# Relation passes of a graph network: messages rectified and scanned in PSUM, mixed rows kept in the product's bank, rings of four for the third pass's results

### Which function is being tuned?

```python
def _cell(h_in, relv, W, b, src, dst, rel, n_nodes):
    msg = jax.nn.relu(h_in[src] + relv[rel])
    s = jax.ops.segment_sum(msg, dst, num_segments=n_nodes)
    cnt = jax.ops.segment_sum(jnp.ones((src.shape[0],), msg.dtype), dst, num_segments=n_nodes)
    red = s / jnp.maximum(cnt, 1.0)[:, None]
    return red @ W.T + b

h = _cell(h, relvecs[0], lin_w[0], lin_b[0], edge_src, edge_dst, edge_rel, n)
for l in range(1, 3):
    h_prev = h
    _h = jax.nn.relu(_layer_norm(h, ln_w[l - 1], ln_b[l - 1]))
    h = h_prev + _cell(_h, relvecs[l], lin_w[l], lin_b[l], edge_src, edge_dst, edge_rel, n)
h = _layer_norm(h, ln_w[-1], ln_b[-1])
# around it: x = _layernorm(x + h)
```

### What was edited?

The rectified messages no longer go to a tile in SBUF (mT): ScalarE writes them back to the bank they came from, and the scan reads that bank. The mixed rows y no longer go to SBUF: `mix` adds in the product's bank, and the squares, the next bias, the norm and `gamma` read it there. The products have four banks where they had two, the messages four in the first two passes and still two in the third. In the first two passes `next_bias` moves by a round and `norm` works in the bank; `cut` moves the rows to SBUF. In the third, the turned rows and the result rows (nT, res) have rings of four buffers where they had two, and the waits follow.

```diff
@@ -1614,15 +1614,13 @@
         self.G = q.sb("G", [P, 4, KT, D])
         self.Y = 2 if self.last else 4
         self.oh = q.sb("oh", [8, self.Y, BLOCK])
-        self.mT = q.sb("mT", [P, 2, BLOCK])
         self.agT = q.sb("agT", [P, self.Y, BLOCK])
-        self.y = q.sb("y", [P, self.Y, KT, D])
         self.yb = q.sb("yb", [P, 4, KT, D]) if l < 2 else None
         self.prev = q.sb("prev", [P, 4, KT, D]) if l else None
         self.junk = q.sb("junk", [P, KT, D])
         self.ss, self.sd, self.rr = (q.sb(n, [P, 4, KT]) for n in ("ss", "sd", "rr"))
-        self.pt = [q.ps(f"t{j}") for j in range(2)]
-        self.pw = [q.ps(f"w{j}") for j in range(2)]
+        self.pt = [q.ps(f"t{j}") for j in range(2 if self.last else 4)]
+        self.pw = [q.ps(f"w{j}") for j in range(4)]
         self.gin, self.ohin, self.pin = (q.sems(n, 4) for n in ("rows_in", "kinds_in", "before_in"))
         if l < 2:
             self.stored, self.ystored = q.sems("stored", 4), q.sems("y_stored", 4)
@@ -1633,10 +1631,10 @@
             self.parts = kn.end_norm(q)
             self.nrm = self.parts[0]["o"] = q.sb("nrm", [P, 2, KT, D])
             self.gr, self.nm = self.parts[2], self.parts[-1]
-            self.e = kn.end_steps(self.parts, lambda b, k: self.y[:, b.m % self.Y, k, :], self.rr, self.ym, self.rrd, lambda n: kn.slot_at(kn.n0, kn.NP, n), None,
+            self.e = kn.end_steps(self.parts, lambda b, k: self.pw[b.s4][:, k * P:(k + 1) * P], self.rr, self.ym, self.rrd, lambda n: kn.slot_at(kn.n0, kn.NP, n), None,
                                   kn.lw[:, 2, :])
-            self.nT = q.sb("nT", [P, 2, BLOCK])
-            self.res = q.sb("res", [P, 2, KT, D])
+            self.nT = q.sb("nT", [P, 4, BLOCK])
+            self.res = q.sb("res", [P, 4, KT, D])
             self.pn, self.pr = q.ps("nt"), q.ps("r")
             self.tstored, self.rstored = q.sems("turned_stored", 4), q.sems("rows_stored", 4)
             self.gate, self.xb, self.ntr, self.ntk, self.rm, self.rk = (
@@ -1671,11 +1669,11 @@
         def store_nT(b):
             done(sp, self.ntk, b)
             sp.sem_inc(self.gate, 1)
-            sp.dma_start(kn.hTs[0][bass.ds(b.n, 1)].rearrange("b p n -> (b p) n"), self.nT[:, b.s2, :]).then_inc(self.tstored[b.s4], 16)
+            sp.dma_start(kn.hTs[0][bass.ds(b.n, 1)].rearrange("b p n -> (b p) n"), self.nT[:, b.s4, :]).then_inc(self.tstored[b.s4], 16)
 
         def store_rows(b):
             done(sp, self.rk, b)
-            sp.dma_start(kn.slot_at(kn.st[0], kn.NP, b.n), self.res[:, b.s2]).then_inc(self.rstored[b.s4], 16)
+            sp.dma_start(kn.slot_at(kn.st[0], kn.NP, b.n), self.res[:, b.s4]).then_inc(self.rstored[b.s4], 16)
 
         return ([(load, 0)] + ([(load_prev, 2)] if l else []) + ([(load_x, 5), (store_nT, 11), (store_rows, 12)] if self.last else
                                                                [(store_y, 8), (store, 10)]))
@@ -1702,10 +1700,10 @@
         def messages(b):
             landed(pe, self.ohin, b)
             landed(pe, self.gin, b, 0, 16 * KT)
-            done(pe, self.mtk, b, 2)
+            done(pe, self.scn, b, len(self.pt))
             if l == 0:
                 done(pe, self.shd, b)
-            pt = self.pt[b.s2]
+            pt = self.pt[b.m % len(self.pt)]
             pe.matmul(pt[:, :], kn.relv[:, l, :], self.oh[:, b.m % self.Y, :], start=True, stop=False)
             for k in range(KT):
                 share = kn.shares[:, bass.ds(b.n * KT + k, 1), :].rearrange("p o n -> p (o n)")
@@ -1714,9 +1712,9 @@
 
         def product(b):
             done(pe, self.scn, b)
-            done(pe, self.ym, b, 2)
-            for k in range(KT):
-                mm = pe.matmul(self.pw[b.s2][:, k * P:(k + 1) * P], self.agT[:, b.m % self.Y, k * P:(k + 1) * P], kn.Wr[:, l, :], start=True, stop=True)
+            done(pe, self.gr if self.last else self.um, b, 4)
+            for k in range(KT):
+                mm = pe.matmul(self.pw[b.s4][:, k * P:(k + 1) * P], self.agT[:, b.m % self.Y, k * P:(k + 1) * P], kn.Wr[:, l, :], start=True, stop=True)
             mm.then_inc(self.wm, 1)
 
         def turn(b):
@@ -1730,7 +1728,7 @@
             done(pe, self.ntk, b)
             done(pe, self.rk, b, 1)
             for k in range(KT):
-                mm = pe.matmul(self.pr[:, k * P:(k + 1) * P], self.nT[:, b.s2, k * P:(k + 1) * P], kn.Wn[:, 0, :], start=True, stop=True)
+                mm = pe.matmul(self.pr[:, k * P:(k + 1) * P], self.nT[:, b.s4, k * P:(k + 1) * P], kn.Wn[:, 0, :], start=True, stop=True)
             mm.then_inc(self.rm, 1)
 
         return [(product, 3)] + ([(turn, 9), (rows, 10)] if self.last else []) + [(messages, 1)]
@@ -1740,15 +1738,15 @@
 
         def relu(b):
             done(act, self.mtm, b)
-            done(act, self.scn, b, 2)
-            act.activation(self.mT[:, b.s2, :], self.pt[b.s2][:, :], ACT.Relu).then_inc(self.mtk, 1)
+            pt = self.pt[b.m % len(self.pt)]
+            act.activation(pt[:, :], pt[:, :], ACT.Relu).then_inc(self.mtk, 1)
 
         def square(b):
             done(act, self.ym, b)
             done(act, self.sdm, b, 4)
             done(act, self.sq, b, 1)
             for k in range(KT):
-                last = act.activation(self.junk[:, k, :], self.y[:, b.m % self.Y, k, :], ACT.Square, scale=D ** -0.5, accum_out=self.ss[:, b.s4, k:k + 1])
+                last = act.activation(self.junk[:, k, :], self.pw[b.s4][:, k * P:(k + 1) * P], ACT.Square, scale=D ** -0.5, accum_out=self.ss[:, b.s4, k:k + 1])
             last.then_inc(self.sq, 1)
 
         def deviation(b):
@@ -1762,16 +1760,14 @@
 
         def keep_turned(b):
             done(act, self.ntr, b)
-            done(act, self.rm, b, 2)
-            if not isinstance(b.n, int) or b.n >= 2:
-                act.wait_ge(self.tstored[(b.m + 2) % 4], (b.i + (b.m - 2) // 4 + 1) * 16)
-            act.activation(self.nT[:, b.s2, :], self.pn[:, :], ACT.Copy).then_inc(self.ntk, 1)
+            done(act, self.rm, b, 4)
+            landed(act, self.tstored, b, 4)
+            act.activation(self.nT[:, b.s4, :], self.pn[:, :], ACT.Copy).then_inc(self.ntk, 1)
 
         def keep_rows(b):
             done(act, self.rm, b)
-            if not isinstance(b.n, int) or b.n >= 2:
-                act.wait_ge(self.rstored[(b.m + 2) % 4], (b.i + (b.m - 2) // 4 + 1) * 16)
-            act.activation(self.res[:, b.s2].rearrange("p k d -> p (k d)"), self.pr[:, :], ACT.Copy).then_inc(self.rk, 1)
+            landed(act, self.rstored, b, 4)
+            act.activation(self.res[:, b.s4].rearrange("p k d -> p (k d)"), self.pr[:, :], ACT.Copy).then_inc(self.rk, 1)
 
         if self.last:
             return [(deviation, 5), (self.e["deviation2"](act), 7), (keep_turned, 9), (square, 4), (keep_rows, 10), (norm, 8), (relu, 1)]
@@ -1784,7 +1780,7 @@
             done(v, self.mtk, b)
             done(v, self.scn, b, 1)
             done(v, self.wm, b, self.Y)
-            run_scan(v, kn, b, self.agT[:, b.m % self.Y, :], self.agT[:, (b.m - 1) % self.Y, BLOCK - 1:BLOCK], self.mT[:, b.s2, :]).then_inc(self.scn, 1)
+            run_scan(v, kn, b, self.agT[:, b.m % self.Y, :], self.agT[:, (b.m - 1) % self.Y, BLOCK - 1:BLOCK], self.pt[b.m % len(self.pt)][:, :]).then_inc(self.scn, 1)
 
         def spread_shares(b):
             c = bass.ds(b.n * KT, KT)
@@ -1792,20 +1788,20 @@
 
         def mix(b):
             done(v, self.wm, b)
-            done(v, self.sq, b, self.Y)
             if l:
                 landed(v, self.pin, b)
-            done(v, self.gr if self.last else self.un, b, self.Y)
+            pw = self.pw[b.s4]
             before = self.prev[:, b.s4].rearrange("p k d -> p (k d)") if l else spread(kn.br[:, 0, :], KT)
             if l:
-                v.tensor_tensor(self.y[:, b.m % self.Y].rearrange("p k d -> p (k d)"), self.pw[b.s2][:, :], before, ALU.add).then_inc(self.ym, 1)
+                v.tensor_tensor(pw[:, :], pw[:, :], before, ALU.add).then_inc(self.ym, 1)
             else:
-                v.tensor_tensor(self.y[:, b.m % self.Y], self.pw[b.s2][:, :].rearrange("p (k d) -> p k d", k=KT), before, ALU.add).then_inc(self.ym, 1)
+                rows = pw[:, :].rearrange("p (k d) -> p k d", k=KT)
+                v.tensor_tensor(rows, rows, before, ALU.add).then_inc(self.ym, 1)
 
         def next_bias(b):
-            done(v, self.ym, b)
+            done(v, self.sq, b)
             landed(v, self.ystored, b, 4)
-            v.tensor_tensor(self.yb[:, b.s4], self.y[:, b.m % self.Y], spread(kn.br[:, l + 1, :], KT), ALU.add).then_inc(self.yn, 1)
+            v.tensor_tensor(self.yb[:, b.s4], self.pw[b.s4][:, :].rearrange("p (k d) -> p k d", k=KT), spread(kn.br[:, l + 1, :], KT), ALU.add).then_inc(self.yn, 1)
 
         def scale(b):
             done(v, self.sdm, b)
@@ -1814,14 +1810,16 @@
 
         def norm(b):
             done(v, self.rrd, b)
-            landed(v, self.stored, b, 4)
-            for k in range(KT):
```

(10 more changed lines are left out.)

### Where does the old version spend its time?

The page is one execution under the profiler, slowest core; times in us unless marked ns, Lnnn a source line. Parts: engine busy times, 40 slices in busy tenths (PEclk is TensorE's granted clock), DMA queues, the critical chain, the costliest instruction groups (busy, mean ns, idle before and its releaser), DMA issues. The chain is left out here.

```text
span 5234.4 us, 104308 instructions
## 1 busy us (share of the span) xinstructions
PE 3823.6 (73%) x23663; PEld 3147.4 (60%) x23663; DVE 3793.3 (72%) x10843; ACT 3176.2 (61%) x11279; POOL 2889.9 (55%) x2759
## 2 busy tenths in 40 slices
PE   6355889876877676577767767677688887967775
PEld 5254778765557455555655545466576676856665
DVE  1575889987869787887977767677577675746665
ACT  2022879786868687787753323366687685645554
POOL 0474767604730770175017767666374765757776
PEclk8698999988989898899766666688899998978777
DMA  8899999756965885598653446455598896772221
GB/s 183 117 295 276 378 371 294 248 149 188 286 202 155 238 280 170 158 281 263 169 165 119 131 147 188 153 180 185 187 307 284 271 305 224 245 173 58 64 67 55
DMA packets 918272, 1074.23 MB, mean 205 GB/s; under 512 B 202779, under 2 KB 565065, under 8 KB 917106
## 3 DMA queue, kind: packets, MB, share of 16 engines
q1 hardware_dynamic: 763570, 890.24, 52.2%
q0 software_dynamic: 90944, 180.06, 14.2%
q10 hardware_dynamic: 63556, 1.81, 1.7%
HBM read 509.54 MB, written 566.14 MB: 206 GB/s over the span
## 5 line engine op out<-in xcount | busy, mean ns | idle before, releaser
L2359 POOL DMA_INDIRECT H<-gat_rows,src_i x784 | 803.2, 1024 | 879.8 <-POOLq L80 641.8
L1910 POOL DMA_INDIRECT s_G<-sage_rows,src_i x588 | 604.1, 1027 | 363.5 <-issue 162.5
L1696 POOL DMA_INDIRECT r_G<-rel_rows,idx x392 | 438.4, 1118 | 207.9 <-issue 111.9
L2548 PE MATMUL p_M<-Wg,p_hT 128*128 128x132 f32 x2352 | 337.8, 287 | 64.2 <-DVE p_res L2605 49.5
L1709 PE MATMUL r_t<-r_oh,relv 8*128 8x512 f32 x294 | 227.1, 861 | 207.9 <-issue 94.6
L1744 ACT ACTIVATE r_mT<-r_t 128x512 f32<-128x512 f32 x147 | 87.3, 594 | 457.4 <-PE r_t L1712 457.3
L2548 PEld LDWEIGHTS p_M<-Wg,p_hT 128*128 128x128 f32 x2352 | 290.9, 192 | 115.2 <-issue 98.2
L2605 DVE SCALAR_TENSOR_TENSOR p_res<-p_M,p_rr,cg 128x132 f32<-128x132 f32 x1176 | 334.0, 346 | 2.3 <-PE p_M L2548 1.4
L1305 PE MATMUL d_S<-ones,d_sqT 128*128 128x1 f32 x1568 | 228.6, 267 | 135.9 <-DVE d_ve L1450 135.9
L2687 PEld LDWEIGHTS p_pl_p<-Wn,p_pl_h 128*128 128x128 f32 x1568 | 204.2, 197 | 205.3 <-ACT p_pl_h L2781 156.3
L2687 PE MATMUL p_pl_p<-Wn,p_pl_h 128*128 128x128 f32 x1568 | 223.7, 288 | 136.1 <-ACT p_pl_h L2781 134.2
(11 more groups left out here) (482 smaller groups left out, 12290.6 us busy)
## 6 DMA issues: line engine op xcount, KB each, us to landing
gat_rows<-p_res SPq DMA_DIRECT2D x294, 264.0 KB
sage_rows<-p_pl_s SPq DMA_DIRECT2D x294, 256.0 KB
gat_rows<-x_row SPq DMA_DIRECT2D x98, 536.0 KB
gat_rows<-d_res SPq DMA_DIRECT2D x147, 264.0 KB
d_hs<-gat_rows SPq DMA_DIRECT2D x147, 256.0 KB
s_hT<-sage_slots_t SPq DMA_DIRECT2D x147, 256.0 KB
slot_rows<-H SPq DMA_DIRECT2D x49, 544.0 KB, 11.3
x_x<-in_x SPq DMA_DIRECT2D x98, 256.0 KB
```

The lines of the kernel that those rows point to most:

```text
L1696: pool.indirect_dma_start(self.G[:, g % 4, k, :], None, table, bass.IndirectOffsetOnAxis(index[:, c:c + 1], 0), bounds_check=bound, oob_is ...
L1910: pool.indirect_dma_start(self.G[:, g % 4, k, :], None, kn.st[self.l], bass.IndirectOffsetOnAxis(kn.idx[:, c:c + 1], 0), bounds_check=boun ...
L2359: pool.indirect_dma_start(kn.H[:, c, 0:width], None, table, bass.IndirectOffsetOnAxis(index[:, c:c + 1], 0), bounds_check=bound, oob_is_er ...
L2548: mm = pe.matmul(self.pM[self.bank(b, j)][:, k // 2, (k % 2) * TW:(k % 2 + 1) * TW], self.hT[l][:, b.s2, k * P:(k + 1) * P], kn.Wg[:, l, : ...
```

### How fast was the old version?

| | before |
|---|---|
| median of 3 runs | 5241.16 us |
| the profiled execution: time, span | 5236.16 us, 5234.4 us |
| busy share: TensorE, VectorE, ScalarE, GpSimd | 73%, 72%, 61%, 55% |
| gathers of the relation passes, first to last of each (about) | 2737 to 3030, 3050 to 3330, 3360 to 3691 us |
| a scan of 128x512 from SBUF (relation pass, L1606), mean | 1281 ns |
| a scan of 128x512 from PSUM (attention stage, L1444), mean | 1273 ns |

### What happened to the run time?

Faster: a run takes 2.5% less time than it did.

| | before | after |
|---|---|---|
| median, us (4 runs each, same chip) | 5238.56 | 5110.74 |
| lowest and highest, us | 5229.94, 5247.69 | 5107.20, 5113.40 |
| ratio, 95% interval | 1 | 0.9745 (0.9729 to 0.9762) |
| span of the profiled execution, us | 5234.4 | 5106.8 |

The change takes away 128 us. The prediction had counted 47 (35 and 12).

What follows compares the result with a forecast made beforehand. The prediction took GpSimd's gathers to pace the first two passes and the turned rows' store loop to hold back the third: 5241 - 35 - 12 = 5194 us, 8 in 10 between 5166 and 5222.

Steps and rivals of the forecast that it cites:

- 35 us: Third pass: gain taken from rings of four, which take the turned rows' store off the loop; at most 49.9 us.
- 12 us as a guess: First two passes: fewer VectorE operations with all operands in SBUF could cut the mean gather by 0.03 us, 12 us together.
- to gather at the same density: First pass: said to gather as densely as the second, where 195 gathers of 1.116 us set the pace.
- is off that path, so I count nothing for it: First two passes: removing the message copy in SBUF and waits on two buffers counted as nothing, beside GpSimd's gathers.
- The 49.9 us of GpSimd's wait for messages: Third pass: GpSimd's wait for messages behind the turned rows' store, called the most that can come back this way.
- bounded next at 6 us by the loads of x: Third pass: loads of x, already costing VectorE 23.3 us, were to bound the rounds next at about 6 us.
- the store of the turned rows: Third pass: ScalarE waits 84.9 us for this store two blocks back; TensorE's turn, the messages and GpSimd wait behind.
- The scan reads PSUM at the same price: Scan of the messages: reading PSUM was to cost 1.27 us beside 1.28 us in the table.
- GpSimd paces the first two passes: Second pass: gathers set the pace, 277 us in all with 0.3 us waiting for TensorE; first pass likewise.
- The strongest way to slower: PSUM writes stretch VectorE's and ScalarE's steps 0.1 us each, third pass grows 0.5 us a block: 5260 us; slower 0.04.

### Why was the prediction wrong?

It said faster, by 47 us (5241 to 5194); it was faster by 128 us. It named two places. In the third pass the mechanism was right and the term too small, 35 us where 66 came. In the first two passes it put next to nothing, 12 us as a guess without a cause, where 54 came; that the direction was right there is luck as much as reading.

**The main cause of the miss: operations of VectorE with two SBUF inputs stretch GpSimd's gathers, and in the first two passes the gathers are the path.** The prediction saw that some gathers took 1.0 us and others up to 2, and that fewer operations would have all operands in SBUF. It then guessed 0.03 us off the mean gather, 12 us for two passes. The mean went from 1.203 to 1.046 us in the first pass and from 1.116 to 0.996 us in the second; the passes got 30.9 and 23.5 us shorter, 54 us in all. The rows had the size in them: the excess over the shortest gather was 0.12 us in the second pass, times 196 is 23 us, and a look at which operation runs when a long gather starts names the scan for 15.0 of the 23.3 us. The prediction also took the first pass to gather at the same density as the second; it did not, its mean was 1.203 us and the excess 40.4 us. With the messages alone sent through SBUF again, which puts back the scan's second SBUF input (and with it ScalarE's copy target and its wait for the scan), the two passes grew by 21.7 and 21.9 us. With the last such operations removed, every gather of all three passes took about 1.0 us and the kernel lost another 23 us.

The step that failed was therefore this one: what the change removes in the first two passes "is off that path, so I count nothing for it". The copy was off the path, but where it lay was not. Its place cannot be costed by parts either: messages in PSUM alone gained 0.08% (not clear of noise), mixed rows in PSUM alone 0.44%, both 1.3%. A gather that no longer falls into the scan falls into the next operation of that kind.

**The third pass: 35 us expected, 66 us measured (53.6 us up to the last gather, 12.7 us behind it).** Two buffers for the turned rows close a loop: ScalarE can't fill one before its store two blocks back has landed, and TensorE and the gathers wait behind it. That was right: with rings of two and everything else of the change, the pass took 323.1 us, as before it (321.3 us), and with rings of four 267.7 us. Three sizes were off.
- The 49.9 us of GpSimd's wait for messages were called the most that could come back. They were the wait beside stretched gathers. With nearly all stretches gone and the loop left, the wait was 73.9 us. The ceiling is the pass at one gather per 1.30 us, 254 us, so 67 us.
- The rounds (one block each) were to be bounded next at 6 us by the loads of x. They came down from 7.33 to 5.57 us, and VectorE's wait for x fell with them, from 23.3 to 2.7 us: it was no second limit.
- The blocks still under way when the last gather has started run through the same loop. They were left out and gave 12.7 us.

The prediction also took the store of the turned rows as the only one. With two buffers for the result rows alone, ScalarE waited 48.9 us for their store, the round was 6.42 us and the third pass 286.7 us; with two for the turned rows alone the pass took 312.6 us. Both rings were needed. What is left open in this pass is how much of the shorter round comes from TensorE's clock, granted at 0.76 to 0.84 between 3400 and 3550 us before and at 1.00 after.

**What was right.** The scan reads PSUM at the same price (1276 and 1282 ns). GpSimd paces the first two passes, so more banks for the messages bring nothing: with two banks everywhere the ratio was 0.9758, with four 0.9763. The strongest way to slower, PSUM writes that stretch the steps by 0.1 us each, did not come: `mix` takes 689 ns where it took 683. (Its price was off too: 0.5 us a block over 49 blocks on 5241 us is 5265 us, not 5260.)

### What carries over to other kernels?

When an engine that paces a stage issues the same command hundreds of times, compare its mean with its shortest; if they differ, ask what the neighbours ran at the start of the long ones, and price the whole excess, not a share of it. Moving one input of an elementwise operation to PSUM can pay through another engine even where the operation itself gets no faster, but here most of it came only once the neighbouring operations were moved as well. A wait read beside another limit is no ceiling for what removing it brings; the ceiling is the stage at the pace of the engine that can't go faster.

### What did the runs show of the hardware?

- A gather on GpSimd (indirect transfer of 128 rows, indices in SBUF) that starts while VectorE runs an operation with two tensor inputs in SBUF is held, and ends 0.80 to 0.88 us behind that operation, mostly 0.87. It held for scans, additions and scalar-tensor-tensor operations of float32. Over the 14 traces, of the gathers that started at least 0.10 us into such an operation and 0.22 us ahead of its end, 871 of 871 were stretched by over 0.03 us; of those with none running at their start 2 of 6735, and these two started 0.02 and 0.03 us ahead of one. Within the operation's first 0.1 us both happen (166 held, 35 not). With one input in PSUM no gather was held: 0 of 196 in the second pass after, though 59 of them ran beside a scan for over 0.3 us. The Trainium skill says this in "SBUF — State Buffer", section "Who interferes with whom": a VectorE instruction with two SBUF inputs contends with a GpSimd instruction that reads SBUF. The traces agree.
- What counts is the order. Gathers that started 0.03 and 0.12 us ahead of such an operation took 1.00 us, and VectorE lost nothing by coming second: in the kernel before the scan took 1.28 us whether a gather ran at its start (119 times) or not (24). The same section of the Trainium skill says that issue order decides who blocks. The traces agree for a gather that comes second; that VectorE would block when it comes second they do not show.
- Such operations back to back held a gather through both in one case alone: spread_shares and `cut`, 26 of 26 gathers in the kernel with messages in PSUM alone (1.90 us in the lines shown). A scan with the next bias directly behind it did so in 0 of 80 in the kernel before. What makes the difference stays open.
- The hits come back block after block, since the gathers release the rounds that disturb them. One added operation of 0.67 us per block hit 10 gathers of 196, while spread_shares, left alone by the change of its neighbours, went from 0.5 to 24.9 us of stretch.
- TensorE's granted clock in the third pass was 0.72 to 0.93 in the 50 us stretches in which the turned rows' store closed the loop (3400 to 3550 us: 0.76 to 0.84 before), and 1.00, the level of 2.4 GHz, in every stretch from 3350 to 3550 us after. Between 3500 and 3550 us busy matmuls went from 39.3 us (192 of them) to 42.6 us (272). How much of the shorter round is owed to the faster clock and how much to the missing wait was not separated.
